# Moving a ScalarE copy of finished output sums by one pair of chunks in a causal attention kernel

## What was changed

`LAG_E` goes from 1 to 0. With `c` the odd chunk in whose turn TensorE multiplies a half's last chunk, `(c + LAG_E) | 1` was c+2 and is now c: ScalarE's copy stands behind the exponentials of the pair (c-1, c), ahead of those of the pair (c+1, c+2). The first 127 of the 128 copies move; the last already stood at the end. TensorE's, VectorE's and the DMA queue's programs are the same.

```diff
-        BATCH, LAG_P, LAG_E, LAG_F = 2, 2, 1, 4
+        BATCH, LAG_P, LAG_E, LAG_F = 2, 2, 0, 4
```

## The computation

```python
scores = jax.nn.relu(jnp.einsum('bhqd,bhkd->bhqk', q, k)) * R_hat[None]
scores = jnp.where(causal[None, None], -jnp.inf, scores)
attn = jax.nn.softmax(scores / np.sqrt(hd).astype(x.dtype), axis=-1)
ctx = jnp.einsum('bhqk,bhkd->bhqd', attn, val)
return ctx.transpose(0, 2, 1, 3).reshape(b, n, h * hd) @ Wo + bo
```

## Where the time went without the edit

| | us |
|---|---|
| time, median of 3 runs | 3997.76 (3996.48 to 3999.89) |
| the profiled execution's own time | 4004.27 |
| its span in the trace | 4002.4 |
| TensorE matmul busy in the span | 3659.5 (91%) |
| VectorE busy in the span | 2795.4 (70%) |
| ScalarE busy in the span | 1652.0 (41%) |
| mean granted TensorE clock | 0.985 of full |

### One profiled run, no edit

One profiled execution on the slowest core, in us unless ns is written; L12 is line 12 of the kernel. 1 busy time (PEld: TensorE's weight loads), 2 busy tenths in 40 slices (PEclk: granted clock), 3 DMA queues, 4 the chain that ended last, 5 costly groups with the idle time before them and its releaser, 6 DMA issues.

```text
span 4002.4 us, 121402 instructions
## 1 busy us (share of the span) xinstructions
PE 3659.5 (91%) x50432; PEld 2251.0 (56%) x50432; DVE 2795.4 (70%) x5593; ACT 1652.0 (41%) x3138; POOL 846.4 (21%) x1486
## 2 busy tenths in 40 slices
PE   7999999999999999888888888888888888888888
PEld 4555555555555555455555555565555655655565
DVE  4444444444444443598999998999999989898996
ACT  3222222222222221255555555555555555555554
POOL 2333333333333333111111111111111111111110
PEclk9999999999999999899999999999999999999999
DMA  3010000010100002221222222223122213222221
GB/s 101 30 32 31 31 31 31 31 31 31 31 31 31 31 26 69 82 62 51 64 66 66 64 71 62 72 73 87 55 74 75 71 61 87 64 67 66 76 73 38
DMA packets 111297, 223.21 MB, mean 56 GB/s; under 512 B 8160, under 2 KB 85472, under 8 KB 102624
## 3 DMA queue, kind: packets, MB, share of 16 engines
q1 hardware_dynamic: 110816, 216.19, 18.4%
HBM read 165.70 MB, written 50.47 MB: 54 GB/s over the span
## 4 chain that ended last, share of the span: by engine, by line
PE 37%; DVE 15%; issue 5%; ACT 2%; DMA 0%; ACTq 0%; POOL 0%; DVEq 0%; POOLq 0%
PE ps_attn L951 14%; PE ps_attn L928 11%; PE ps_attn L969 10%; DVE rows L865 9%; DVE rows L874 5%; PE ps_attn L995 1%; ACT probs L803 1%; ACT o_parts L815 0%; PE ps_attn L984 0%; DVE inv L878 0%; DVE row_max L865 0%; DMA y<-y_dram 0%; DMA out<-y 0%; PE ps_attn L977 0%; DVE y L892 0%
## 5 line engine op out<-in xcount | busy, mean ns | idle before, releaser
L803 ACT ACTIVATE probs<-ps_attn 128x512 f32<-128x512 f32 x2176 | 1182.5, 595 | 995.7 <-PE ps_attn L951 993.7
L969 PE MATMUL ps_attn<-probs,vx 128*32 128x128 f32 x17408 | 808.3, 279 | 170.0 <-issue 107.4
L951 PE MATMUL ps_attn<-ident,rows 64*128 64x64 f32 x17408 | 792.2, 231 | 18.1 <-issue 13.7
L874 DVE TENSOR_SCALAR rows<-rows,row_max 128x1664 f32<-128x1664 f32 (+15 forms) x1024 | 801.4, 783 | 0.0
L951 PEld LDWEIGHTS ps_attn<-ident,rows 64*128 64x128 f32 x17408 | 644.0, 141 | 241.8 <-issue 181.8
L796 POOL TENSOR_SCALAR_AFFINE_SELECT rows<-rows 128x128 f32<-128x128 f32 x1024 | 302.3, 295 | 1992.0 <-DVE rows L874 1992.0
L969 PEld LDWEIGHTS ps_attn<-probs,vx 128*32 128x32 f32 x17408 | 476.8, 111 | 414.1 <-issue 129.9
L441 DVE TENSOR_TENSOR act<-ps,silu_w 128x512 f32<-128x512 f32 x256 | 175.2, 689 | 641.9 <-POOL silu_w L238 641.9
L238 POOL TENSOR_TENSOR silu_w<-silu,weightT 128x512 f32<-128x512 f32 x256 | 339.2, 1325 | 1066.3 <-ACT silu L312 1065.4
L865 DVE CUSTOM_DVE_ANT_0 rows<-ps_attn,early 128x1024 f32<-128x1024 f32 (+7 forms) x512 | 503.7, 984 | 70.4 <-PE ps_attn L928 65.2
L865 DVE CUSTOM_DVE_ANT_0 rows<-ps_attn,factor 128x1024 f32<-128x1024 f32 (+7 forms) x512 | 503.4, 983 | 63.4 <-PE ps_attn L928 58.3
(11 more groups left out here) (105 smaller groups left out, 2921.0 us busy)
## 6 DMA issues: line engine op xcount, KB each, us to landing
early<-table SPq DMA_DIRECT2D x32, 1024.0 KB, 19.2
factor<-table SPq DMA_DIRECT2D x32, 1024.0 KB, 19.2
q_parts<-early SPq DMA_DIRECT2D x96, 128.0 KB
k_parts<-early SPq DMA_DIRECT2D x96, 128.0 KB
early<-q_parts SPq DMA_DIRECT2D x32, 384.0 KB
early<-k_parts SPq DMA_DIRECT2D x64, 192.0 KB
qx<-q_parts SPq DMA_DIRECT2D x32, 384.0 KB
kx<-k_parts SPq DMA_DIRECT2D x64, 192.0 KB
```

Source lines behind the costliest of these rows:

```text
L803: nc.scalar.activation(dst, src, func, scale=scale).then_inc(t_read, 1)
L874: nc.vector.tensor_scalar(row, row, 0.0, top[:, s % NTOP:s % NTOP + 1], ALU.max, ALU.subtract).then_inc(row_done, 1)
L951: last[h] = nc.tensor.transpose(bank_of("half", (j, h))[:, at:at + HALF], rows[q][own, r, k * P:(k + 1) * P], ident[own, own])
L969: last = mm(ps[a * QW:(a + 1) * QW, ACC, q * P:(q + 1) * P].rearrange("p (h c) -> p h c", h=2), vx[u % 2][:, k, :], probs_of(c, a), start= ...
```

## Measured

Run time went down by 2.2%.

The change makes the kernel 2.2% faster: 3909.72 us, median of 4 runs (3905.60 to 3917.06), against 3998.61 us for the kernel before (median of 4). The ratio is 0.978, with a 95% interval of 0.9763 to 0.9797; 89 us are gained (81 to 95 by the interval). The profiled execution took 3905.6 us and its span is 3903.7 us, 98.7 us less than the span of the trace before, so the two traces differ by 10 us more than the medians. The granted clock is 0.978 (0.985 before).

The account below looks back on a forecast made before the run. The prediction took TensorE and VectorE, neither full, to stall each other through two score slots. Two thirds of TensorE's 170 us idle ahead of products, 113 us, off 3997.8 gave 3885 us, range 3848 to 3935.

Parts of the forecast that it names:

- The mechanism: At each half's end: TensorE's products wait for a copy behind two exponentials; nearly all 170.0 us idle, 1.33 us per copy.
- 1.55 us named issue: At a half's end, TensorE's stand from 2415.44 to 2417.00, called issue by the trace but claimed to end with the copy.
- The two thirds: Share of TensorE's 170 us idle ahead of products taken as saved, 113 us; some becomes waits for VectorE's score slots.
- one fraction for all 128 copies: In the attention: 1.33 us of wait per copy, two thirds of the 170 us total taken as gain, halves not distinguished.
- The way to a slower kernel: VectorE limits, TensorE's wait is slack; each late-started copy delays exponentials 0.39 us, 50 us in all: 4048 us; slower, chance 0.02.

## Looking back

### Why the prediction was right, and where it was loose

**The mechanism held.** The prediction said that TensorE stands still at each half's end, because the copy that it waits for is queued behind two exponentials, and that the copy in front hides under the transposes. Its idle time ahead of the products fell from 170.0 to 19.5 us, and the kernel from 3998.6 to 3909.7 us (ratio 0.978, interval 0.9763 to 0.9797). That the wait is the cause was shown by putting it back: with the copy still early, but TensorE made to wait for the two exponentials, the kernel took 3978.9 us. So 69 of the 89 us hang on the wait for the exponentials in front of the copy. The other 20 (10 to 21 by the interval) come from the copy itself no longer following them.

**"Issue" was the copy.** The prediction read 1.55 us named issue as this wait. Moving the second halves' copies alone took these waits away (idle time named issue ahead of the products 107.4 us to 6.5 us), while the 62.0 us that the trace itself gives to the copy stayed.

**The two thirds: a size that came out near, for another reason.** Of the 170 us the prediction gave up 57, as TensorE's gain would turn into waits for VectorE. 113 us were forecast and 89 measured, inside the range (3910 in 3848 to 3935). But TensorE's waits for VectorE's row maximum grew by 7 us only (110.1 to 117.5). What grew was the idle time that the trace names issue: without the copy's own share it was about 24 us (107.4 + 13.7 + 1.8, less 64 times 1.55), and it is 57.5 us now (17.3 + 34.8 + 5.4). TensorE's busy time in the attention also rose, from about 1,999 to 2,010 us, at a lower granted clock (0.97 instead of 0.98). So that the sum fell within 24 us of the measured gain is in part luck.

**What the prediction didn't have: TensorE runs out of instructions.** All 37 stalls named issue in the changed kernel end 1.20 to 1.62 us behind the landing of a 16,384-byte transfer that the trace calls "instruction". One of them was followed through four kernels: 1.70 us before, 1.52 with the second halves' copies moved, 2.66 with the first halves' or all moved. The 0.96 us of the first half's wait, just ahead of it, turned into 0.96 us of stall. In the 2 us ahead of the transfers that came late, 14.5 data transfers were under way on average, and 3.2 ahead of the others. That the data transfers delay them is argued, as no run took those away.

**The halves are not worth the same.** The prediction took one fraction for all 128 copies. The second halves' copies alone gave 83 us for some 99 us of wait, the first halves' alone 10 us for 62. With the first halves alone, 34 of the 62 us came back as idle time named issue and 8 as waits for VectorE. VectorE was seen to be the limit in an undisturbed unit (a batch and head during which TensorE has nothing but the attention's own work and next to no stall). There, before, it idled 1.44 us behind the second half's stand of 1.55 us, and 0.22 us behind the first half's stand of 0.95 us. After the change such a unit takes 32.73 us instead of 34.49, with VectorE never idle. But with VectorE relieved (the row maximum subtracted from half of each row) the first halves' copies were still worth only 10 to 15 us over the kernel, although 1.15 us instead of 0.30 in an undisturbed unit, and 36 of their 61 us turned into idle time named issue. So over the kernel the stalls took more of the first halves' wait than VectorE did.

**Nothing on the other side.** The way to a slower kernel was that the copy pushes the exponentials back by 0.39 us. At the half's end that was compared they start 0.81 us behind the first transpose in both kernels.

The wait itself can't just be dropped, although the next products go to other columns. The Trainium skill, in "PSUM — Partial Sum Buffer", section "PSUM bank collisions raise a hardware error", says that two engines may not be in one bank and quadrant at once, whichever bytes they touch. No run here shows it, as every kernel kept the wait.

### What to carry to other kernels

When one engine waits for a small copy, look at what stands in front of that copy in its own engine's queue: here 0.39 us of copy made 1.55 us of wait, as two exponentials that depended on the waiting engine's later work were queued first. Price such a wait at each place where it occurs, by what the engine meets next, and not by its own length: 99 us of wait at one place were worth 83 us, and 62 us at another 10. Expect a wait that is taken away to uncover whatever it had hidden, here stalls at fixed places of TensorE's program. And don't take a nearly full engine's shrinking idle time for the cause of a gain: here VectorE's busy time was 2795 us before and 2785 after, so its idle time had to shrink with the time in any case.

### What the runs showed of the hardware

- TensorE's stalls named issue are waits for its own instructions: in the changed kernel's attention all 37, 0.21 to 3.93 us each and 57.5 us together, end 1.20 to 1.62 us behind the landing of a 16,384-byte transfer of the kind "instruction". The 20 that the kernel before has inside groups of equal instructions recur at the same matmuls in the changed kernel, 17 of them longer and 3 shorter. Where the waits for the exponentials were put back, with 63 more instructions in the program, they stand up to 27 matmuls earlier. The Trainium skill, in "Runtime: NRT & Kernel Launch", section "Instruction fetch mechanics", says that an engine's instructions are fetched in blocks ahead of use and that this is mostly hidden. The trace agrees with "mostly": of some 360 such transfers in the attention, 37 were not hidden.
- After a stall of 2.48 us the same 16 transposes took 1.09 us instead of 0.71, and the granted clock of the stretch from there on is 0.50, that is the lower of the two levels (1.2 and 2.4 GHz), where it was 1.00 in the 4 us ahead of 2650.00. The 400 us around it have 0.96, where 0.98 stood before. The timeline of the changed kernel, and the busy times of a stretch behind the stall (matmuls 3.40 us, weight loads 2.35, granted clock third from the end):

```profile
2646.55 0.71 PE L951 MATMUL ps_attn<-ident,rows 64*128 64x64 f32 x16
...
2650.72 1.09 PE L951 MATMUL ps_attn<-ident,rows 64*128 64x64 f32 x16 [2.48 <-issue]
```

```profile
2650.80:2654.20 3.40, 3.40 (x52) 2.35 (x54) 1.33 (x3) 1.08 (x2) 0.29 (x1) 0.50 0.19 69
```
